# Paired value blocks, four banks at the end, and written-out middle batches in a transformer step

## The diff under test

In the differential attention the loop over the two middle batches is written out on all engines. The values of two heads go into one bank: each head's 16 columns stand beside 16 columns of zeros, and the second head adds to the first. The copy, the turn back and the gather then come once for two heads. At the start the mask and the rest of the inputs are asked for after the weights, VectorE copies one of the two weights into its order and makes the third parts of the first two products, and the turns of the inputs come ahead of the products. In the tail the squares are taken in pieces, and the turns and the output projection use four banks.

At the end of the cross attention the last batch's second half of reciprocals is spread by products with a selection matrix instead of a DMA to memory and back. The output projection goes in two halves of the heads into four banks. The rounding of the third batch's hidden values and its down projection are spread over the last feed-forward. The last down projection starts with the first rounded tiles, and the last store is cut in two.

```diff
...
-        v = sb("v", [P, TOK_TILES, DIM + DH])
+        v = sb("v", [P, TOK_TILES, HEADS // 2, 3, DH])
...
-        gather_cols = sb("gather_cols", [P, DH])
...
+        gather_cols = sb("gather_cols", [P, 2 * DH])
...
-        START = [("in", 0), ("in", 1), ("qk", 0), ("in", 2), ("in", 3), ("qk", 1)]
+        START = [("in", 0), ("in", 1), ("in", 2), ("in", 3), ("qk", 0), ("qk", 1)]
...
+        TAIL_BANKS = {("turn_o", 0): job_ps, ("turn_o", 1): score_ps[0], ("out", 0): score_ps[1], ("out", 1): score_ps[2]}
...
             for u in range(UNITS):
                 body(0, u, True, False, False)
-            with eng.Fori(1, BATCH - 1) as b:
+            for b in range(1, BATCH):
                 for u in range(UNITS):
-                    body(b, u, False, False, False)
-            for u in range(UNITS):
-                body(BATCH - 1, u, False, True, False)
+                    body(b, u, False, b == BATCH - 1, False)
             for u in range(UNITS, UNITS + TAIL):
                 body(BATCH - 1, u, False, True, True)
...
+        def by_maps(j):
+            return ((wk, wq)[j][:, :, :].rearrange("p k (f d s) -> p (k f) d s", d=DH, s=MAPS_PER_TILE),
+                    raw_w[:, j].rearrange("p k (f s d) -> p (k f) d s", d=DH, s=MAPS_PER_TILE))
...
                 load_weights(((raw_w[:, 0], "W_k"), (raw_w[:, 1], "W_q")), S["w_in"])
+                sp.wait_ge(S["w_in"], 32)
                 load_mask(0, 0)
                 load_x(slice(TOK_TILES, ALL_TILES), S["rest_in"])
                 load_weights(((wv, "W_v"), (wo, "W_o")), S["rest_in"])
...
-                for kind, i in START:
-                    if kind == "qk":
-                        third_part(0, i)
...
-                    if not (isinstance(b, int) and b == 0 and w == 0):
-                        pe.wait_ge(S["gathered"], b * HEADS + w // TOK_TILES)
+                    if h % 2 == 0 and not (isinstance(b, int) and b == 0 and w == 0):
+                        pe.wait_ge(S["gathered"], b * BLOCKS + w // (2 * TOK_TILES))
                     for k in range(TOK_TILES):
-                        mm = pe.matmul(value_ps[32 * k:32 * (k + 1), :], v[:, k, h * DH:h * DH + 32], attnT[:, place(h, k), :], start=True, stop=True)
+                        mm = pe.matmul(value_ps[32 * k:32 * (k + 1), :], v[:, k, h // 2, h % 2:h % 2 + 2, :].rearrange("p s d -> p (s d)"),
+                                       attnT[:, place(h, k), :], start=h % 2 == 0, stop=h % 2 == 1)
                     mm.then_inc(S["values"], 1)
...
                 def turn_out(b, w):
-                    pe.wait_ge(S["value_copied"], b * HEADS + w // TOK_TILES + 1)
+                    pe.wait_ge(S["value_copied"], b * BLOCKS + w // (2 * TOK_TILES) + 1)
                     for q in range(TOK_TILES):
-                        mm = pe.matmul(value_ps[:, q * DH:(q + 1) * DH], value_part[:, q * P:(q + 1) * P], gather_cols[:, :], start=True, stop=True)
+                        mm = pe.matmul(value_ps[:, q * 2 * DH:(q + 1) * 2 * DH], value_part[:, q * P:(q + 1) * P], gather_cols[:, :], start=True, stop=True)
                     mm.then_inc(S["out_turned"], 1)
...
-                    if (s := stage(u, TURN_OUT, first, tail)) and s[1] == 0:
+                    if (s := stage(u, TURN_OUT, first, tail)) and s[1] == 0 and s[0] % 2:
                         turn_out(b, s[2])
...
                             if kind in ("turn_o", "out") and at + UNITS == u:
                                 if (kind, i) == ("turn_o", 0):
                                     pe.wait_ge(*released("v", 1, b))
-                                else:
-                                    pe.wait_ge(*released(*{("turn_o", 1): ("turn_o", 0), ("out", 0): ("turn_o", 1), ("out", 1): ("out", 0)}[kind, i], b))
+                                    pe.wait_ge(S["masked"], BATCH * UNITS * MAPS)
                                 if (kind, i) == ("out", 0):
                                     pe.wait_ge(S["oT_ready"], b * 2 + 2)
-                                product(kind, i, b)
+                                product(kind, i, b, TAIL_BANKS[kind, i])
...
                         act.wait_ge(S["w_in"], 32)
-                        for j, w in enumerate((wk, wq)):
-                            act.copy(w[:, :, :].rearrange("p k (f d s) -> p (k f) d s", d=DH, s=MAPS_PER_TILE),
-                                     raw_w[:, j].rearrange("p k (f s d) -> p (k f) d s", d=DH, s=MAPS_PER_TILE)).then_inc(S["w_ready"], 1)
+                        act.copy(*by_maps(0)).then_inc(S["wk_ready"], 1)
...
-                    if (s := stage(u, COPY_VALUES, first, tail)) and s[1] == 0:
+                    if (s := stage(u, COPY_VALUES, first, tail)) and s[1] == 0 and s[0] % 2:
                         copy_values(b, s[2])
...
+                def third_part(c, i):
+                    dve.wait_ge(S["rest_ready"], c * 8 + i + 1)
+                    dve.tensor_copy(part[:, i % 2, 1, :], rest[:, :]).then_inc(S["part2"], 1)
+                    dve.wait_ge(S["part2"], c * 8 + i + 1)
+                    dve.tensor_tensor(part[:, i % 2, 2, :], rest[:, :], part[:, i % 2, 1, :], ALU.subtract).then_inc(S["part3"], 1)
                 normalise_x(0)
-                for n, (kind, i) in enumerate(START):
-                    if kind == "qk":
-                        split(i, 0, START_BANKS[n])
-                dve.tensor_reduce(gather_cols[:, :], ident[:, :].rearrange("p (g d) -> p d g", g=4)[:, 0:DH, :], AX.X, ALU.add).then_inc(S["sel_ready"], 1)
-                dve.wait_ge(S["rest_in"], 48)
-                statistics(range(TOK_TILES, ALL_TILES))
+                dve.wait_ge(S["w_in"], 32)
+                dve.tensor_copy(*by_maps(1)).then_inc(S["wq_ready"], 1)
+                dve.tensor_reduce(gather_cols[:, :], ident[:, :].rearrange("p (g d) -> p d g", g=4), AX.X, ALU.add).then_inc(S["sel_ready"], 1)
                 dve.wait_ge(S["small_in"], (4 + P // DH) * 16)
                 for i in range(2):
                     own.done(dve.tensor_tensor(lam_in[:, 2 * i, :], lam_in[:, 2 * i, :], lam_in[:, 2 * i + 1, :], ALU.mult))
                 own.wait()
...
-                s.then_inc(S["dve_setup"], 1)
-                dve.tensor_scalar(rms_col[:, 1:2], rms_col[:, 0:1], 1.0 - LAMBDA_INIT, None, ALU.mult).then_inc(S["dve_setup"], 1)
+                s.then_inc(S["lam_ready"], 1)
+                dve.tensor_scalar(rms_col[:, 1:2], rms_col[:, 0:1], 1.0 - LAMBDA_INIT, None, ALU.mult).then_inc(S["lam_ready"], 1)
+                for n, (kind, i) in enumerate(START):
+                    if kind == "qk":
+                        split(i, 0, START_BANKS[n])
+                        third_part(0, i)
+                dve.wait_ge(S["rest_in"], 48)
+                statistics(range(TOK_TILES, ALL_TILES))
...
                 def gather(b, h, w):
-                    dve.wait_ge(S["out_turned"], b * HEADS + w // TOK_TILES + 1)
-                    dve.tensor_tensor(o_heads[:, h, :, :], value_ps[:, 0:TOK_TILES * DH].rearrange("p (q d) -> p q d", d=DH),
-                                      row_inv[:, h, 0, :].rearrange("p (q a) -> p q a", a=1).broadcast_to([P, TOK_TILES, DH]), ALU.mult
+                    dve.wait_ge(S["out_turned"], b * BLOCKS + w // (2 * TOK_TILES) + 1)
+                    dve.tensor_tensor(o_heads[:, h - 1:h + 1, :, :], value_ps[:, 0:2 * TOK_TILES * DH].rearrange("p (q m d) -> p m q d", m=2, d=DH),
+                                      row_inv[:, h - 1:h + 1, 0, :].rearrange("p m (q a) -> p m q a", a=1).broadcast_to([P, 2, TOK_TILES, DH]), ALU.mult
                                       ).then_inc(S["gathered"], 1)
...
+                def squares_of(heads, c, done):
+                    own.done(dve.tensor_tensor(o_norm[:, :, heads, :], o_heads[:, heads, :, :].rearrange("p h q d -> p q h d"),
+                                               o_heads[:, heads, :, :].rearrange("p h q d -> p q h d"), ALU.mult))
+                    own.wait()
+                    s = dve.tensor_reduce(small[:, 1, :].rearrange("p (h q) -> p q h", q=TOK_TILES)[:, :, heads], o_norm[:, :, heads, :], AX.X, ALU.add)
+                    if done:
+                        s.then_inc(S["ms_ready"], 1)
...
-                        if at == OUT_SQUARES:
+                        if tail and out:
+                            last_head = out[0]
+                            dve.wait_ge(S["gathered"], c * BLOCKS + last_head // 2 + 1)
+                            squares_of(slice(0 if at < 2 * TOK_TILES else last_head - 1, last_head + 1), c, last_head == HEADS - 1)
+                        if at == OUT_SQUARES and not tail:
                             squares(c)
                         if at == OUT_NORM:
...
                 for u in range(UNITS):
                     body(0, u, True, False, False)
-                with dve.Fori(1, BATCH - 1) as b:
-                    own.loop(b, DVE_A, 1)
+                for b in range(1, BATCH):
                     for u in range(UNITS):
```

(179 more changed lines are left out.)

62 lines of the change are left out of this document (23 added, 39 removed).

## What the kernel has to compute

```python
x = x + diff_attention(layernorm(x), ctx, ctx, mask, ...)   # 4 batches x 512 tokens x 256, 16 heads of 16
x = x + experts(layernorm(x), ...)                          # top-1 of 8
x = x + cross_attention(layernorm(x), ctx, ...)             # 16 heads of 64
x = x + ternary_ffn(x, ...)                                 # layernorm inside, below
...
# diff_attention
s1 = q1 @ k1.T * SCALE + mask; s2 = q2 @ k2.T * SCALE + mask
attn = softmax(s1) - lam * softmax(s2)
out = attn @ v                                              # per head 512 x 16
out = out / sqrt(mean(out * out, -1) + EPS) * rms_scale * (1 - LAMBDA_INIT)
return out @ W_o
# cross_attention
out = softmax(clip(q @ k.T * scale, -11, 11)) @ v
return out @ Wo + bo
# ternary_ffn: bit_linear rounds each token to 127 steps of its maximum, and the weights to -1, 0, 1
h = bit_linear(x, w1); h = silu(depthwise_conv1d(h, 3 taps)); return bit_linear(h, w2)
```

## The kernel as it stood

| what | us |
|---|---|
| median of 3 runs | 1569.67 (1566.54 to 1577.98) |
| profiled execution, its own time | 1577.03 |
| span of its trace | 1575.2 |
| TensorE busy | 1305.4 (83%) |
| VectorE busy | 1104.3 (70%) |
| ScalarE busy | 885.6 (56%) |
| GpSimd busy | 359.9 (23%) |

### One profiled run, no edit

The page is one execution under the profiler, slowest core; times in us unless marked ns, Lnnn a source line. Parts: engine busy times, 40 slices in busy tenths (PEclk is TensorE's granted clock), DMA queues, the critical chain, the costliest instruction groups (busy, mean ns, idle before and its releaser), DMA issues. The chain is left out here.

```text
span 1575.2 us, 21509 instructions
## 1 busy us (share of the span) xinstructions
PE 1305.4 (83%) x6316; PEld 735.5 (47%) x6330; DVE 1104.3 (70%) x2517; ACT 885.6 (56%) x1909; POOL 359.9 (23%) x230
## 2 busy tenths in 40 slices
PE   3788889868988888768999947989899999999551
PEld 1354445434554454454999922345225423632331
DVE  3999999969998999453222247654886688477676
ACT  2899889869998999523121104632563256245321
POOL 2211300221012000003000045810770175047200
PEclk8989979979899899769999979999999999999776
DMA  7766844555347434085555541110011002001100
GB/s 213 187 192 190 219 125 146 157 153 148 121 142 197 144 134 134 1 268 201 196 184 168 178 130 51 27 28 14 0 28 28 27 0 54 0 14 27 28 13 14
DMA packets 105902, 168.60 MB, mean 107 GB/s; under 512 B 8896, under 2 KB 63248, under 8 KB 104400
## 3 DMA queue, kind: packets, MB, share of 16 engines
q1 hardware_dynamic: 100512, 159.74, 34.1%
q0 software_dynamic: 1984, 4.72, 1.0%
q10 hardware_dynamic: 3312, 3.02, 0.5%
HBM read 131.79 MB, written 10.49 MB: 90 GB/s over the span
## 5 line engine op out<-in xcount | busy, mean ns | idle before, releaser
L455 ACT ACTIVATE a_prob<-a_prob,a_neg_max 128x512 f32<-128x512 f32 x512 | 370.8, 738 | 15.5 <-DVE a_neg_max L567 15.0
L567 DVE CUSTOM_DVE_ANT_0 a_prob<-a_bank,a_mask 128x512 f32<-128x512 f32 x512 | 333.6, 680 | 4.9 <-PE a_bank L350 4.9
L350 PE MATMUL a_bank<-a_k_packed,a_q_packed 96*128 96x512 bf16 x512 | 183.1, 404 | 70.7 <-DVE a_neg_max L567 49.3
L585 DVE SCALAR_TENSOR_TENSOR a_attn<-a_prob,a_coef 128x512 f32<-128x512 f32 x256 | 209.6, 819 | 29.7 <-PE a_bank L350 17.5
L1675 ACT ACTIVATE c_prob<-c_prob 128x1024 f32<-128x1024 f32 x128 | 135.0, 1056 | 121.0 <-DVE c_prob L1801 120.3
L359 PE MATMUL a_bank<-ident,a_attn 128*128 128x128 f32 x1024 | 172.9, 295 | 26.2 <-ACT a_attnT L463 25.4
L1801 DVE TENSOR_SCALAR c_prob<-c_scores 128x1024 f32<-128x1024 f32 x128 | 153.5, 1212 | 54.3 <-PE c_scores L1406 52.9
L359 PEld LDWEIGHTS a_bank<-ident,a_attn 128*128 128x128 f32 x1024 | 128.3, 151 | 128.7 <-ACT a_attnT L463 60.4
L463 ACT COPY a_attnT<-a_bank 128x512 f32<-128x512 f32 x256 | 151.7, 594 | 8.3 <-PE a_bank L359 4.3
L1358 POOL TENSOR_TENSOR c_key_sum<-c_key_sum,c_prob 128x1024 f32<-128x1024 f32 x64 | 152.0, 2375 | 8.8 <-POOL c_key_sum L1358 4.1
L1406 PE MATMUL c_scores<-c_qT,kT 64*128 64x512 f32 x512 | 136.5, 644 | 18.7 <-DVE c_prob L1801 13.4
(11 more groups left out here) (265 smaller groups left out, 1868.9 us busy)
## 6 DMA issues: line engine op xcount, KB each, us to landing
a_mask<-in_mask_Bx16xSxS_ff_dram SPq DMA_DIRECT2D x64, 1024.0 KB, 5.6
b_w<-in_L_ffn_W_dram SPq DMA_DIRECT2D x24, 1024.0 KB, 4.8
a_k_packed<-a_part SPq DMA_DIRECT2D x96, 128.0 KB, 4.7
a_q_packed<-a_part SPq DMA_DIRECT2D x96, 128.0 KB, 5.4
b_w_all<-in_L_ffn_W_dram SPq DMA_DIRECT2D x8, 1024.0 KB, 12.0
c_recip_b<-c_recip_d SPq DMA_DIRECT2D x16, 512.0 KB, 5.6
x_sorted<-zeros SPq DMA_DIRECT2D x24, 128.0 KB, 5.6
b_x_slots<-x_sorted SPq DMA_DIRECT2D x24, 128.0 KB, 2.9
```

Of the source, the lines that this page charges most:

```text
L350: pe.matmul(score_ps[n % 4][:, :], q_packed[:, hm, q * P:(q + 1) * P], k_packed[:, hm, :], start=True, stop=True).then_inc(S["scores"], 1)
L455: act.activation(tile, tile, ACT.Exp, bias=neg_max[:, h % 2, q, m:m + 1], scale=-1.0, accum_out=row_sum[:, h % 2, m, q:q + 1]).then_inc(S[ ...
L567: dve.tensor_tensor_reduce(prob[:, h % 2, q, m, :], score_ps[(u * MAPS + m) % 4][:, :], mask[:, h % 2, q, :], -1.0, 3.0e38, ALU.add, ALU.m ...
L585: dve.scalar_tensor_tensor(out=attn[:, h % 2, q, :], in0=prob[:, h % 2, q, 1, :], scalar=coef[:, h % 2, q:q + 1], in1=prob[:, h % 2, q, 0, ...
```

## Timing with the edit

Faster: a run takes 2.7% less time than it did.

| | median, us | range | runs |
|---|---|---|---|
| before | 1573.83 | 1566.54 to 1584.06 | 4 |
| after | 1530.34 | 1529.40 to 1536.76 | 4 |

The ratio is 0.9728, 95% interval 0.9662 to 0.9794: the kernel became 43.5 us faster. The profiled execution took 1529.4 us, with a span of 1527.6 us.

What follows compares the result with a forecast made beforehand. VectorE, with ScalarE close behind, was taken to pace the differential attention, and a chain of handovers the kernel's last stretch. Gains 10 + 7 + 3 + 6 + 10 + 8 = 44 us gave 1525 us, range 1508 to 1547 us.

Steps and rivals of the forecast that it cites:

- The loop, forecast 10 us: Differential attention's middle batches, written out, lose the turn of the loop at 340 to 360 us: 10 us back.
- The rival, longer code fetched late: Middle batches: eight stalls cost 80 us, the turn's 10 us is lost, about 1615 us; slower by over 1%: chance 0.03.
- The pairing of two heads' value blocks: Differential attention's steady part: 64 gathers of 222 ns become 32 of perhaps 290 ns, fewer handovers; 7 us in all.
- The start, with the weights ahead of the mask: Kernel start, VectorE still from 10 to 20 us: weights ahead of the mask and VectorE sharing their reordering bring 3 us.
- the attention's tail in four banks: Attention's end, 660 to 670 us: half as many value handovers, squares by pieces and four banks bring 6 us.
- The end of the cross attention: Four small products replace the reciprocals' 6.56 us memory trip; half the output projection runs ahead of that wait: 10 us.
- The last feed-forward: Kernel's end: third batch's down projection moved, last one runs while rounding goes on, store cut in two: 8 us.
- the down projection of 3.59 us no longer stands ahead of the last batch's first products: Last feed-forward: moving this down projection from ahead of those products was one part of the 8 us forecast there.

Runs made afterwards that it cites:

- straight kernels: The kernel after, or it with middle batches in one-turn loops, the old cross attention and feed-forward, or reciprocals through memory; four batches 583.4 to 589.1 us.

## Afterwards

### Why the prediction came out right, and where it did not

The forecast was 1525 us from 44 us of gains; measured were 1530.34 us from 43.5, since the kernel before itself ran at 1573.83 us in the comparison and not at 1569.67. That the gains agree to 0.5 us is luck: the kernel before alone scattered over 17.5 us. The shares of the single steps are the better test.

**The main cause.** Three parts carry the 43.5 us. The written-out middle batches: with the loop put back alone the kernel took 1545.17 us, 14.8 more. The paired value blocks: with single heads alone 1543.64 us, 13.3 more. The new end of the kernel: with the old cross attention and feed-forward alone 1552.08 us, 21.7 more. The three add up to 49.8, some us more than the whole, as each of these times holds changes of several us in stages that its edit did not touch. In the traces, in the stages that the edits do touch, the loop is worth 11.8 us, the pairing 9.1 and the end 17.4. The start and the tail, which were not run alone, bring 7.0 more without the pairing's share there. That makes 45.3 of the 47.6 us between the two traces.

**The loop, forecast 10 us.** The forecast took the turn of the loop away, and only its rival gave a reason, code that comes late; the size was right (11.8 us in the four batches; 8.8 to 14.5, by which of the straight kernels one compares with), and the runs narrow down the cause. The sixteen units around the start of the second middle batch, eight on either side, took 51.6 us before, where TensorE had stopped for 7.47 us, and 37.6 after; with the loop put back alone 48.1. There TensorE stopped for 6.91 and 4.74 us, waiting for no other engine, and VectorE for 8.63 us behind it. With the real loop kept and hint_back_edge alone added, ten instructions more, the stops vanished, the sixteen units took 37.8 us, and the four batches 587.3 us instead of 597.9 (586.1 as straight code). So the stop is not the loop's register work, which stayed. That it is the code at the jump's target arriving late is my reading: q8 and q14, of the kind instruction, moved two packets each in TensorE's stop of 6.91 us, and with the stops went q8's five packets between 300 and 355 us. No trace names what TensorE waited for, and a mere shift of the code by the added instructions was not tried by itself. In whole time hint_back_edge brought nothing (1546.66 us): later stages gave back most of what the turn had gained, 3.7 us of it in one turn of the cross attention at a granted clock of 0.95 (155.2 us against 151.4 at 0.99).

**The rival, longer code fetched late, eight stalls and 1615 us.** It did not happen. The straight batches show no such stop (in the kernel after, the waits from 33 to 619 us hold none of "issue" on TensorE or VectorE), and the instruction queues moved less than before (0.70 to 0.61 MB and 0.42 to 0.35 MB), and less than with the loop put back alone (0.67 and 0.46 MB). The stops of 4.74 to 7.47 us on TensorE stand only at the turn, in the two kernels with its plain loop.

**The pairing of two heads' value blocks, forecast 7 us in the steady part.** Near, as far as the scatter lets one say: with single heads alone the four batches took 5.6 us more, partly as VectorE's busy time (3.2 us) and partly as its waits (2.4). Four traces with the same straight, paired attention lie between 583.4 and 589.1 us, so against them single heads (591.7 us) cost 2.6 to 8.3. The gather came out as estimated, 32 of 286 ns for 64 of 222. Outside the batches the pairing was worth 2.6 us in the tail and 0.9 at the start.

**The start, with the weights ahead of the mask, forecast 3 us, and the attention's tail in four banks, forecast 6 us.** Measured 2.7 and 7.8 between the two traces; of the tail, 2.6 are the pairing's. Neither was run alone.

**The end of the cross attention, forecast 10 us.** Measured 11.3. The forecast let four small products take the place of the reciprocals' trip through memory, whose way back was 6.56 us on the chain. The trip was the smaller part: putting it back alone lengthened this stretch by 4.1 us. VectorE had waited only 5.33 us for it, since it took maxima meanwhile, and a new wait of 1.37 us for TensorE took some of the DMA's place. With the trip back the stretch was still 7.2 us shorter than before the change (23.6 against 30.8). That is left to the other edits to this stretch, the output projection in halves and in four banks above all; they were not run one by one.

**The last feed-forward, forecast 8 us: one step of it failed.** The sum is near, 6.7 us. But the step "the down projection of 3.59 us no longer stands ahead of the last batch's first products" brought nothing: the third batch's down projections now stand ahead of later products of the same stretch, VectorE waits 1.56 and 3.82 us behind them, 5.38 in all, where the waits for them had been 3.81 and 1.25, and the part up to the end of the convolution's taps is 0.6 us longer than before. What gained is the finish: last rounding to last addition 7.5 to 2.35 us, the maxima 0.9 us less, the store 3.7 to 2.6.

### What to carry to other kernels

Look for stretches at a loop's turn in which an engine waits for nothing that the profile shows: here one turn cost some 10 us, and one batch more of written-out code brought no stop. If work moves to another place on the same engine, ask what it will stand ahead of there: the third batch's down projections only changed the products that wait behind them. A transfer taken off the chain is worth what an engine really waited for it, less the next wait behind it (6.56 us on the chain, 5.33 waited, 1.37 for the next, 4.1 gained).

### What the runs showed that I had not expected

- An edit in one place brought stops in an untouched loop elsewhere. Whenever VectorE's loop over the middle batches was put back after the change, VectorE also stopped at the turn of the cross attention's loop, some 870 us later (2.93 and 2.25 us; 3.02 and 2.37; 2.61 and 2.84), with no wait to show. With the attention written out, and in the kernel before, it did not. The stretch took 151.4 to 155.2 us with the stops and 147.7 to 150.0 in the six traces without. What decides this was not tried.
- A lower granted clock of TensorE went with part of the loss. With hint_back_edge, TensorE stood still for 3.74 us behind VectorE's stop, the granted clock was 0.75 in the 10 us that followed, and that turn took 155.2 us. In the plain loop TensorE stood still there for 3.35 us, 10 us at 1.00 followed, and the turn took 151.4 us. Why the clock fell in the one and not in the other is open.
- Most of the cost of the turn goes with TensorE's loop alone: with TensorE written out and the other engines looping, the eight units up to the turn took 21.0 us, against 27.7 with all engines looping and 19.1 to 20.7 in straight code.
